# The scan's end: one ScalarE copy ahead of the squares of m, and two PSUM banks for the last four projections

### What does this kernel compute?

```python
x = x + L0(_gn(x), ...)        # selective scan; its last steps:
    y = y * silu(z)
    out = y @ out_proj_w.T     # 1024 -> 512 channels: "the projection"
x = x + L1(_gn(x), m)          # group norm of the new x, then:
    xn = l2norm(xf); mn = l2norm(m)     # m: (1024, 512)
    score = xn @ mn.T
    idx = argmax(score, axis=1)
    ...
    out = softmax(score) @ new_m
```

### Which lines change?

The block gets a PSUM tile of two banks, `last_ps`. The last chunk's projections 0 and 2 write its first bank, 1 and 3 its second, each in one go of 8 matmuls by the new `project_last`; 0 and 1 wait for no copy, 2 and 3 wait for the copy of the projection two before. On ScalarE the copy of projection 0 moves to before the squares of m; the copies of 1 and 2 stay behind the root, and that of 3 between the two groups of `high`. The orders of VectorE, GpSimd and SyncE are as they were.

```diff
-        def keep_projection(act, g, m):
+        def keep_projection(act, g, m, bank=o_ps):
             act.wait_ge(s_op, KC * g + m + 1)
             before = KC * g + m - 1
             if begun(before):
                 act.wait_ge(s_sum, before)
-            nc.scalar.activation(o_sb[:, m % 2, :], o_ps[:], ACT.Copy).then_inc(s_o, 1)
+            nc.scalar.activation(o_sb[:, m % 2, :], bank[:], ACT.Copy).then_inc(s_o, 1)
...
         tr = w.ps("tr", [P, 4, T])
+        last_ps = w.ps("last_ps", [P, 2, T])
...
                 keep_projection(act, NG - 2, 3)
+                keep_projection(act, NG - 1, 0, last_ps[:, 0, :])
                 act.wait_ge(keep.m_loaded, 16)
...
                 nc.scalar.activation(norm[:], norm[:], ACT.Sqrt).then_inc(s_root, 1)
-                for m in range(3):
-                    keep_projection(act, NG - 1, m)
+                for m in range(1, 3):
+                    keep_projection(act, NG - 1, m, last_ps[:, m % 2, :])
                 for n in range(4):
                     high(n)
-                keep_projection(act, NG - 1, 3)
+                keep_projection(act, NG - 1, 3, last_ps[:, 1, :])
                 for n in range(4, 8):
                     high(n)
...
+                def project_last(m):
+                    if m >= 2:
+                        pe.wait_ge(s_o, KC * (NG - 1) + m - 1)
+                    for i in range(KD):
+                        done = nc.tensor.matmul(last_ps[:, m % 2, :], w_out[:, i, m * P:(m + 1) * P], yg[:, 1, i, :],
+                                                start=(i == 0), stop=(i == KD - 1))
+                    done.then_inc(s_op, 1)
+
                 for m in range(3):
-                    project(pe, NG - 1, 1, m, 0, KD)
+                    project_last(m)
                 pe.wait_ge(s_mn, KK)
                 for n in range(4):
                     turn_m(n)
-                project(pe, NG - 1, 1, 3, 0, KD)
+                project_last(3)
                 for n in range(4, 8):
                     turn_m(n)
```

### What did one profiled run look like?

The page is one execution under the profiler, slowest core; times in us unless marked ns, Lnnn a source line. Parts: engine busy times, 40 slices in busy tenths (PEclk is TensorE's granted clock), DMA queues, the critical chain, the costliest instruction groups (busy, mean ns, idle before and its releaser), DMA issues. The chain is left out here.

```text
span 4839.9 us, 120025 instructions
## 1 busy us (share of the span) xinstructions
PE 4542.9 (94%) x47164; PEld 2988.6 (62%) x47164; DVE 4098.0 (85%) x4361; ACT 2966.9 (61%) x6018; POOL 3363.5 (69%) x1679
## 2 busy tenths in 40 slices
PE   6999899995899999999999999999998899999999
PEld 5666666663555555555555555555554688888787
DVE  7888888877999999999999999999997676776432
ACT  2666666665777767767777777677764454553211
POOL 0667677664999999999999999999997222222000
PEclk9999999997999999999999999999999999999999
DMA  4444443435233323332233323332332111111453
GB/s 169 142 151 170 162 146 133 153 125 176 67 98 98 98 84 94 98 98 89 89 99 103 103 81 100 96 98 82 98 100 80 48 70 79 79 78 79 194 205 139
DMA packets 195579, 538.39 MB, mean 111 GB/s; under 512 B 15904, under 2 KB 15920, under 8 KB 186016
## 3 DMA queue, kind: packets, MB, share of 16 engines
q1 hardware_dynamic: 190144, 482.41, 30.1%
q0 software_dynamic: 4960, 49.25, 2.6%
HBM read 329.22 MB, written 202.38 MB: 110 GB/s over the span
## 5 line engine op out<-in xcount | busy, mean ns | idle before, releaser
L1047 POOL TENSOR_TENSOR sc_hc<-sc_hc,sc_c_rep 128x1024 f32<-128x1024 f32 x1024 | 2388.8, 2376 | 147.9 <-ACT sc_state L1060 119.5
L1242 DVE TENSOR_TENSOR_SCAN sc_hc<-l_m,sc_state,sc_ring 128x512 f32<-128x512 f32 x2048 | 2424.4, 1273 | 33.3 <-PE sc_ring L1169 28.0
L1092 ACT ACTIVATE l_m<-l1s_v,l_neg_a 128x512 f32<-128x512 f32 x2048 | 1351.4, 707 | 7.8 <-DMA l1s_v<-spill 7.8
L1169 PEld LDWEIGHTS sc_ring<-sc_diag,l1s_iota 64*64 64x64 f32 x32768 | 899.5, 133 | 476.1 <-issue 474.5
L1169 PE MATMUL sc_ring<-sc_diag,l1s_iota 64*64 64x128 f32 x32768 | 1045.1, 274 | 59.9 <-DVE sc_hc L1242 44.5
L1179 PE MATMUL sc_y_ps<-sc_hc,sc_fold 128*64 128x512 f32 x4096 | 938.2, 600 | 0.0
L1060 ACT ACTIVATE sc_state<-sc_hc 128x2 f32<-128x2 f32 x1024 | 207.1, 202 | 632.1 <-DVE sc_hc L1242 631.5
L1179 PEld LDWEIGHTS sc_y_ps<-sc_hc,sc_fold 128*64 128x64 f32 x4096 | 272.2, 137 | 485.6 <-issue 467.1
L1502 POOL TENSOR_TENSOR l_count<-l_count,as_oh 128x1024 f32<-128x1024 f32 x64 | 182.4, 2851 | 506.9 <-DVE as_oh L1696 506.9
L923 PE MATMUL sc_o_ps<-l_et,l_sums 128*128 128x512 f32 x1024 | 499.4, 613 | 17.1 <-ACT l_count L913 11.9
L71 PE MATMUL fr_mm<-fr_xn_hi,l0f_w_in_hi 128*128 128x512 f32 x1024 | 435.9, 426 | 27.1 <-DVE fr_delta L708 11.8
(11 more groups left out here) (191 smaller groups left out, 6388.5 us busy)
## 6 DMA issues: line engine op xcount, KB each, us to landing
sc_duz<-spill SPq DMA_DIRECT2D x128, 768.0 KB, 6.0
l1s_v<-spill SPq DMA_DIRECT2D x256, 256.0 KB, 3.9
spill<-fr_z SPq DMA_DIRECT2D x64, 512.0 KB, 2.8
spill<-fr_u SPq DMA_DIRECT2D x32, 1024.0 KB, 9.9
spill<-fr_du SPq DMA_DIRECT2D x32, 1024.0 KB, 4.3
spill<-fr_delta SPq DMA_DIRECT2D x32, 1024.0 KB, 6.4
sc_c_rep<-bc SPq DMA_DIRECT2D x128, 256.0 KB, 4.2
soft<-l_et SPq DMA_DIRECT2D x16, 2048.0 KB, 6.2
```

Source lines behind the costliest of these rows:

```text
L1047: nc.gpsimd.tensor_tensor(hc[:, p], hc[:, p], c_rep[:, 2 * q:2 * q + 2, :], ALU.mult).then_inc(s_hp, 1)
L1092: nc.scalar.activation(da[:, p % 4, r, :], delta[:, i % 2, p % 2, :], ACT.Exp, scale=keep.neg_a[:, c:c + 1]).then_inc(s_da, 1)
L1169: done = nc.tensor.matmul(to[:, :, k::4], dut[rows, i % 2, k, HALF * h:HALF * h + HALF], diag[rows, u, 4 * q + c:4 * q + 4:2, k, :], start ...
L1242: nc.vector.tensor_tensor_scan(hc[:, p, r, :], da[:, p % 4, r, :], ring[:, SLOT[at], r::2], state[:, i, 2 * p + r:2 * p + r + 1], ALU.mult ...
```

### How long did it take before?

| what | value |
| --- | --- |
| time, median of 3 runs | 4841.48 us |
| time of the profiled execution | 4841.66 us |
| its span | 4839.9 us |
| TensorE matmul busy | 4542.9 us (94%) |
| VectorE busy | 4098.0 us (85%) |
| GpSimd busy | 3363.5 us (69%) |
| ScalarE busy | 2966.9 us (61%) |
| mean granted TensorE clock | 0.981 |
| load of m (2048 KB) in the scan's end, issue to landing | 8.7 us |
| read of a tile of x (256 KB) there, issue to landing | 2.7 us |
| store of a tile there, issue to landing | 2.4 us |

### Did it help?

New time over old: 0.9978, so close to no change.

| what | before | after |
| --- | --- | --- |
| median, 13 runs each | 4838.04 us (4825.72 to 4845.42) | 4826.96 us (4820.53 to 4831.21) |
| ratio, 95% interval | | 0.9978 (0.9971 to 0.9985) |
| span of the profiled execution | 4839.9 us | 4829.1 us |
| the block, from its first ScalarE copy to the end of its last subtraction | 3717.54 to 3765.10: 47.56 us | 3717.97 to 3753.52: 35.55 us |

The kernel is 11.1 us (0.23%) faster by the medians; by the ratio it is 0.22%, with an interval of 0.15 to 0.29% or 7 to 14 us. The median of before is that of the longer series, not the 4841.48 us of its first 3 runs. The block itself, which leaves out what varies in the scan ahead of it, takes 12.01 us less in the profiled executions, one of each kernel.

A forecast was written before the change was run, and what follows sets the result against it. Bound: a queue of three engines, with copy 0 behind ScalarE's squares and root while TensorE idles 9.25 us. Projection 3 12.2 us earlier, less 0.2, gives 12.0 us (0.25%): 4829.5 us, range 4826 to 4833.5.

The forecast's parts named there:

- The main cause: In the block, copy 0 made before m lands lets projections 0 to 2 run back to back, 3717.6 to 3738.4 us.
- The new binding wait: Ahead of projection 3: the scaled m, ready at 3738.78 us, binds; projection 3 starts at 3740.7 in place of 3752.90.
- The step that failed: Block's tail: the read of x for projection 2 makes the first subtractions tight, near 3746.7 us; 0.2 us taken off.
- The strongest way to the other side: Block's tail: reads of x land 2 to 3 us late, kernel ends at about 4832.5 us; within 0.2%, chance 0.2.

### Why was the prediction right, and the one step of it that was not?

**The main cause, which it named.** Before, the last chunk's projection 0 was done, but ScalarE copied it out of the only bank behind eight squares of m and a root; TensorE idled 9.25 us, then ran projection 1 at half clock (8.92 us). Afterwards the three projections run in one piece of 20.84 us, because the copy is made while ScalarE waits for m, and projection 1 has a bank of its own. Between the block's start and its last subtraction the kernel takes 35.55 in place of 47.56 us, 12.01 less; 12.0 was forecast. That they meet within 0.01 us is partly luck: m landed 0.14 us later in the block of the changed kernel, and from the start of the root to the end the block gains 31.27 - 19.12 = 12.15 us. The prediction did not name the clock, though the 1.8 us that the half clock cost projection 1 lie in the stretch that it took away. The whole kernel went from 4838.04 to 4826.96 us, 11.1 us with an interval of 7 to 14; 4829.5 was forecast from a median of before that three runs had put 3.4 us higher. More than 0.2% was forecast and the ratio gives 0.22%, but its interval, 0.15 to 0.29%, takes in 0.2%, so the whole-kernel times do not settle on which side of it the gain lies; the block's 12.01 us are 0.25%.

**The new binding wait.** The prediction said that the scaled m would then release the transposes and projection 3, and put projection 3 at 3740.7 us, 23.2 us into the block. It came at 23.24; in the changed kernel TensorE idles 0.64 us until the scaling is done. With the squares of m taken over a quarter of their columns (the sums leave out the rest) the root came 2.57 us earlier and the block took only 0.97 us less, so TensorE's own work is the next limit, less than 1 us away.

**What each part does.** With the copy moved alone, one bank kept, the block took 38.24 us; with two banks alone, the copy kept behind the root, 39.72. Before, projections 1 and 2 both stood between the root and the transposes. Each part alone takes one of them away; with both no projection is left there, and the gain stops at the scaled m, at 12.01 us and not at 9.32 + 7.84. The prediction treated the two as one, which was enough for the sum. The banks alone gain 1.5 us less than the copy alone: TensorE then idles 3.19 us ahead of projection 2 and runs its start at a clock of 0.51, so that it takes 8.83 us in place of 7.13. Counted from the root the two kernels differ by 1.69 us, which is the whole of that.

**The step that failed: which read of x sits near the path.** The prediction took 0.2 us off because the read for projection 2 would hold up the first four subtractions and through them the last transposes. The first of them came 29.64 us into the block, where the prediction had put it at 29.2. The transposes did wait, 2.45 us in place of 1.91, but moving the subtractions ahead of that wait left the block at 35.68 us. What it had not priced was the read for projection 3. Its landing released the last addition at 3749.13 us. ScalarE's copy had ended at 3748.88, and an addition that waits for a copy starts 0.14 us behind its end (3740.01 and 3740.15 us in a run where it did), so the read came 0.1 us later than the copy. With the statistics of projection 0 ahead of the root, so that the reads for projections 2 and 3 were issued 5.8 and 3.75 us earlier, that addition waited for the copy, and the time from the root to the end fell from 19.12 to 19.00 us. So the term was about 0.1 us in place of 0.2 and belonged to the read for projection 3; the sum hardly felt it.

**The strongest way to the other side did not come.** The prediction held that reads of x late by 2 to 3 us would take the gain below 0.2%. From issue to landing they took 3.0 us by the median of the block, in place of 2.7.

**How much of the forecast a whole-kernel time can bear.** Runs of one kernel spread over 11 to 20 us, as much as the gain or more. In the seven profiled executions the block began anywhere from 3709.0 to 3718.0 us, with nothing edited ahead of it. The 12.01 us are shown by the block in the trace; the runs of the kernel only confirm their size to about 3.5 us either way.

### What carries over to other kernels?

When an engine's list has a short copy that frees a buffer behind a long piece that waits for a load, look for idle time ahead of that load: here the copy fitted into it and cost nothing. Before adding up two remedies, count what stands on the path between the last fixed event (here the root) and the end; two changes that each remove one item from it can meet the next limit together. For a gain of a quarter of a per cent compare the stretch that the change touches, from its first instruction to its last, and let the time of the whole kernel only confirm it.

### What did the runs show of the hardware that was not expected?

- VectorE's scaling of m slowed with GpSimd's additions beside it. Eight operations took 4.27 us where one addition ran beside them, and 5.28 us with two additions (2.86 us) beside them in the kernel with two banks and the copy kept behind the root; single operations there took 473 to 1495 ns. An addition took 2.86 / 2 = 1.43 us there, about as long as the slowest scaling operations, and 1.26 us elsewhere. The Trainium skill, "SBUF — State Buffer", SBUF: two separate sides, states that GpSimd and a VectorE operation in a mode with two ports share a pair of ports as an exclusive lock, which whichever starts first keeps for its whole instruction. The nearly equal durations agree; no row shows the lock itself or the mode of the scaling. By 5.28 - 4.27 us one addition costs the scaling about 1 us, an estimate. The scaling is on the path in the changed kernel, but TensorE's own work stands less than 1 us behind it, so the block would gain less than that without the addition; no run took it away.
- Idle gaps of 1.28, 1.73 and 1.97 us ahead of a projection left it at 6.9 to 7.1 us, while 3.19 and 9.25 us were followed by half the clock and 8.83 and 8.92 us. The length of the gap alone does not tell what follows. In the kernel before, in the scan just ahead of the block, a gap of 2.05 us was followed by 1 us at full clock and then by half the clock, and so it was in the other six profiled executions, some of them with half the clock sooner. The gap, and then three stretches, in whose rows the third number from the right is the granted clock:

```profile
3706.40 1.10 PE L1169 MATMUL sc_ring<-sc_diag,l1s_iota 64*64 64x128 f32 x32 [2.05 <-DVE sc_hc L1242]
3706.40:3707.40 1.00, 1.00 (x32) 0.86 (x32) 1.00 (x2) 0.10 (x1) 1.00 (x2) 1.00 0.77 203
3707.50:3711.00 3.50, 3.50 (x12) 1.06 (x12) 3.44 (x3) 0.23 (x2) 3.50 (x2) 0.51 0.04 13
3711.80:3716.20 4.40, 4.40 (x22) 1.25 (x18) 0.00 (x0) 0.00 (x0) 1.82 (x1) 1.00 0.00 0
```

- The scan ahead of the block ends up to 9 us earlier or later from execution to execution. No run looked into the cause.
